# Attention with its sums one unit further behind the scores, and products split into two column tiles

### What is the reference?

```python
q = sigmoid(einsum('bchw,oc->bohw', gn(x), Wq))        # 8 heads of 32 channels
k = sigmoid(einsum('bchw,oc->bohw', gn(x), Wk))
v = einsum('bchw,oc->bohw', gn(x), Wv)
v = v / maximum(norm(v, axis=head channels), 1e-12)
for w in (1, 2, 4):                                    # windows of 28, 14 and 7 pixels
    wk  = box sum of k over the window round each pixel
    wkv = box sum of (k outer v) over the same window
    attn = einsum(q, wkv) / (einsum(q, wk) + 1e-6)
    outs.append(attn)
x = x + einsum('bchw,oc->bohw', concatenate(outs), Wout) + bout
```

### Which lines change?

The sums follow the scores at two, three and four units instead of one, two and three. The queries, keys, values and output products write their result as two tiles of up to 64 output partitions, each with its own matmul, one behind the other in the queue. The rescaled high half of queries and keys and the squares of the values are computed by ScalarE instead of VectorE. A copy of the normalisation columns into a small buffer is left out; they are read in place.

```diff
         def lag(w):
-            return 1 + w
+            return 2 + w
...
             def norm_of(b):
-                dve.tensor_copy(cur[:], gn.cols[:, bass.ds(b, 1), :].rearrange("p b c -> p (b c)")
-                                ).then_inc(k.s_cur, 1)
-                dve.wait_ge(k.s_cur, since(b + 1))
...
             def qk_low(b, j):
                 dve.wait_ge(k.s_qhi, since(NQK * b + j + 1))
-                dve.tensor_scalar(qh[:, i, 0, at], qh[:, i, 1, at], S_UP, None, ALU.mult
-                                  ).then_inc(k.s_qup, 1)
                 dve.wait_ge(k.s_qup, since(NQK * b + j + 1))
...
-            def squares(b, t):
-                dve.wait_ge(k.s_vf, since(NB * b + t + 1))
-                dve.tensor_tensor(sq[:, t % 4], vf[:, t, :], vf[:, t, :], ALU.mult).then_inc(k.s_sq, 1)
...
             def qk_high(b, j):
+                act.activation(qh[:, i, 0, at], qf[:, i % 2, at], ACT.Copy, scale=S_UP).then_inc(k.s_qup, 1)
                 act.activation(qh[:, i, 1, at], qf[:, i % 2, at], ACT.Copy).then_inc(k.s_qhi, 1)
...
+            def v_square(b, t):
+                act.wait_ge(k.s_xlo, since(CT * (b + 1)))
+                act.wait_ge(k.s_n2, since(NB * b + max(0, t - 3)))
+                act.wait_ge(k.s_vf, since(NB * b + t + 1))
+                act.activation(sq[:, t % 4], vf[:, t, :], ACT.Square).then_inc(k.s_sq, 1)
...
+            def side_by_side(bank, m, n, lhs, rhs, start, stop):
+                for i, (a, o) in enumerate(LO_HI):
+                    for c in range(0, m, 64):
+                        d = min(c + 64, m)
+                        mm = pe.matmul(ring[c:d, bank, 0:n], lhs(a)[:, c:d], rhs(o), start=start and i == 0,
+                                       stop=stop and i == 2, skip_group_check=True)
+                return mm
...
             def qk_product(b, j, bank):
-                    mm = three_passes(pe, ring[:, bank, 0:HALF],
+                    mm = side_by_side(bank, 128, HALF,
...
             def v_product(b, t, bank):
-                    mm = three_passes(pe, ring[0:BP, bank, 0:C],
+                    mm = side_by_side(bank, BP, C,
...
             def y_product(b, j, bank):
-                    mm = three_passes(pe, ring[:, bank, 0:QUARTER],
+                    mm = side_by_side(bank, 128, QUARTER,
```

More of the change, by code:

```diff
@@ L1604, in stage_attention @@
         gn = gn_buffers(sb, kept.stats)
-        cur = sb("cur", [128, 2 * CT])
         wqkv = sb("wqkv", [128, 2, CT, 3, C], F16)
@@ L1636, in stage_attention @@
             (s_const, s_w, s_wmax, s_wscale, s_whi, s_wlo, s_gn, s_gmm, s_sqrt, s_so, s_ones, s_x, s_res,
-             s_cur, s_xn, s_xhi, s_xlo, s_qk, s_sig, s_qhi, s_qup, s_qlo, s_qout, s_vps, s_vf,
+             s_xn, s_xhi, s_xlo, s_qk, s_sig, s_qhi, s_qup, s_qlo, s_qout, s_vps, s_vf,
              s_sq, s_n2, s_n1, s_rn, s_vn, s_vhi, s_vlo, s_s, s_hi, s_lo, s_mid, s_smp, s_av0, s_av1, s_av2,
@@ L1641, in stage_attention @@
                 nc, "a",
-                "const w wmax wscale whi wlo gn gmm sqrt so ones x res cur xn xhi xlo qk sig qhi qup qlo "
+                "const w wmax wscale whi wlo gn gmm sqrt so ones x res xn xhi xlo qk sig qhi qup qlo "
                 "qout vps vf sq n2 n1 rn vn vhi vlo s hi lo mid smp av0 av1 av2 raw0 raw1 raw2 num nrm "
@@ L1817, in norm_of @@
             def norm_of(b):
-                dve.tensor_copy(cur[:], gn.cols[:, bass.ds(b, 1), :].rearrange("p b c -> p (b c)")
-                                ).then_inc(k.s_cur, 1)
-                dve.wait_ge(k.s_cur, since(b + 1))
                 dve.wait_ge(k.s_x, since(16 * (b + 1)))
                 for ct in range(CT):
-                    dve.tensor_scalar(xn[:, ct, :], xb[:, 0, ct, :], cur[:, ct:ct + 1],
-                                      cur[:, CT + ct:CT + ct + 1], ALU.subtract, ALU.mult
+                    dve.tensor_scalar(xn[:, ct, :], xb[:, 0, ct, :], gn.cols[:, b, ct:ct + 1],
+                                      gn.cols[:, b, CT + ct:CT + ct + 1], ALU.subtract, ALU.mult
                                       ).then_inc(k.s_xn, 1)
@@ L1933, in image @@
                         qk_low(b + 1, QK_AT.index(u - 1))
-                    if u - 1 in V_AT:
-                        squares(b + 1, V_AT.index(u - 1))
                     if u - 2 in V_AT:
@@ L1948, in _ @@
             for t in range(NB):
-                squares(0, t)
                 length(0, t)
@@ L2075, in image @@
                         qk_high(b + 1, QK_AT.index(u))
+                    if u in V_AT:
+                        v_square(b + 1, V_AT.index(u))
                     if u == VN_AT:
@@ L2086, in _ @@
                 v_copy(0, t, (NQK + t) % RING)
+                v_square(0, t)
             v_root(0)
```

### Where does the old version spend its time?

The page is one execution under the profiler, slowest core; times in us unless marked ns, Lnnn a source line. Parts: engine busy times, 40 slices in busy tenths (PEclk is TensorE's granted clock), DMA queues, the critical chain, the costliest instruction groups (busy, mean ns, idle before and its releaser), DMA issues. The chain is left out here.

```text
span 4930.7 us, 99391 instructions
## 1 busy us (share of the span) xinstructions
PE 4331.9 (88%) x42744; PEld 3230.8 (66%) x42744; DVE 2704.0 (55%) x3987; ACT 2027.3 (41%) x3193; POOL 159.6 (3%) x116
## 2 busy tenths in 40 slices
PE   4499999999999947799999999999995778777776
PEld 2288989889888924466666666667663545554544
DVE  5644444444444256634444444444437888888886
ACT  4634334334334246533333333333324455444453
POOL 0000000000000000000000000000000110110111
PEclk9799999999999978899999999999997999899998
DMA  4222222222222153312213121121203233223231
GB/s 169 83 67 75 70 74 76 70 65 74 85 64 74 35 182 115 100 49 87 63 55 93 54 84 60 61 88 56 88 12 90 78 86 84 69 74 82 80 82 50
DMA packets 158510, 382.49 MB, mean 78 GB/s; under 512 B 37799, under 2 KB 100759, under 8 KB 153933
## 3 DMA queue, kind: packets, MB, share of 16 engines
q1 hardware_dynamic: 158092, 376.50, 25.7%
HBM read 290.39 MB, written 66.18 MB: 72 GB/s over the span
## 5 line engine op out<-in xcount | busy, mean ns | idle before, releaser
L141 PE MATMUL m_ps_y<-weights,m_hh 128*112 128x512 f16 (+1 forms) x6720 | 1354.8, 358 | 21.0 <-DVE m_hh L1405 21.0
L141 PE MATMUL l_ps_h<-l_xo,weights 128*128 128x224 f16 (+1 forms) x13824 | 1197.0, 246 | 0.6 <-ACT l_h L965 0.6
L141 PEld LDWEIGHTS l_ps_h<-l_xo,weights 128*128 128x128 f16 x13824 | 1163.2, 96 | 34.6 <-issue 0.9
L141 PEld LDWEIGHTS m_ps_y<-weights,m_hh 128*112 128x112 f16 x6720 | 838.3, 130 | 453.1 <-DVE m_hh L1405 24.1
L2177 PE MATMUL a_acc<-a_sm,a_v 112*64 112x392 f16 (+7 forms) x6720 | 531.8, 293 | 205.3 <-DVE a_sm L1874 160.9
L2177 PEld LDWEIGHTS a_acc<-a_sm,a_v 112*64 112x64 f16 x6720 | 301.3, 115 | 426.1 <-DVE a_sm L1874 227.9
L1428 DVE TENSOR_TENSOR m_y<-m_ps_y,m_y 112x512 f16<-112x512 f32 x280 | 177.6, 636 | 712.2 <-ACT m_y L1382 712.2
L1382 ACT ACTIVATE m_y<-m_ps_y 112x512 f16<-112x512 f32 x280 | 154.3, 551 | 825.4 <-PE m_ps_y L141 825.4
L2036 ACT ACTIVATE a_sm<-a_ring 112x784 f16<-112x784 f32 (+3 forms) x448 | 310.4, 693 | 353.7 <-PE a_ring L2154 223.9
L1874 DVE SCALAR_TENSOR_TENSOR a_sm<-a_ring,a_sm 112x784 f16<-112x784 f32 (+3 forms) x448 | 359.8, 803 | 144.4 <-ACT a_sm L2036 143.7
L1885 DVE TENSOR_TENSOR a_sm<-a_sm,a_mask 112x1008 f16<-112x1008 f16 (+10 forms) x672 | 416.1, 658 | 0.0
(11 more groups left out here) (175 smaller groups left out, 3989.9 us busy)
## 6 DMA issues: line engine op xcount, KB each, us to landing
l_cm<-pos_d SPq DMA_DIRECT2D x56, 882.0 KB, 6.4
m_cm<-pos_d SPq DMA_DIRECT2D x56, 882.0 KB, 6.2
h_d<-l_h SPq DMA_DIRECT2D x56, 448.0 KB, 3.2
o_h<-h_d SPq DMA_DIRECT2D x56, 448.0 KB, 3.4
m_h<-h_d SPq DMA_DIRECT2D x56, 448.0 KB, 3.9
l_row<-pos_d SPq DMA_DIRECT2D x56, 441.0 KB, 8.0
m_row<-pos_d SPq DMA_DIRECT2D x56, 441.0 KB, 6.7
q_d<-a_qh SPq DMA_DIRECT2D x16, 1176.0 KB, 4.9
```

The source lines that it names most:

```text
L141: mm = pe.matmul(out, lhs(a), rhs(b), start=start and i == 0, stop=stop and i == 2, skip_group_check=True)
```

### How long did it take before?

| | |
|---|---|
| median of 3 runs | 4932.02 us (4930.15 to 4933.45) |
| the profiled execution | 4932.52 us, span 4930.7 us |
| TensorE matmul busy | 4331.9 us (88%) |
| TensorE weight load busy | 3230.8 us (66%) |
| VectorE busy | 2704.0 us (55%) |
| ScalarE busy | 2027.3 us (41%) |

### Did it help?

The edit saved 1.5% of the run time.

The kernel after takes 4859.61 us (4858.25 to 4862.46) against 4932.74 us before: 73 us less, a ratio of 0.9852 with a 95% interval of 0.9835 to 0.9869. It is 1.5% faster, where 2.5% (125 us) was forecast. The time lies 0.4 us inside the slow edge of the stated range, and the slowest of the four runs lies outside it.

What follows compares the result with a forecast made beforehand. No engine is full throughout the attention stage; a loop of waits among TensorE, VectorE and ScalarE leaves the gaps. Gains of 104 + 20 + 6 less about 5 make 125 us, so 4807 us, range 4765 to 4860.

Steps and rivals of the forecast that it cites:

- largest term: Attention stage: one more unit of lag removes three quarters of VectorE's 138.4 us wait for ScalarE's high half, about 104 us.
- the units where TensorE itself is full: Attention stage: the exception where VectorE would still not find its high half ready despite the longer lag.
- TensorE's wait for the low half: Attention stage: TensorE's first sum of a unit waits 150.6 us for VectorE; with more lag this should nearly vanish.
- one loop seen from both ends: Attention stage: TensorE's 150.6 us and VectorE's 138.4 us waits are the same loop, so only VectorE's counts.
- Giving the rescaling and the squares to ScalarE: Attention stage: VectorE loses 16.2 and 22.9 us of work; ScalarE's in-order queue delays some high halves, so half counts, 20 us.
- The split: Products as two tiles: weight loads no longer behind the other tile's stream, a small gain of about 6 us.
- longer drain at the end: End of the attention stage: the added lag lengthens the finish, a loss of about 5 us.
- The strongest way to a slower time: Split products: paired tiles run one after the other, 250.6 us doubles, ending near 5060 us; chance of slower 0.04.

### Why was the prediction right in direction and too high in size?

The measured gain is 73 us: 4859.6 us, where 4807 us was predicted with a range of 4765 to 4860 us. The direction held; the range held by 0.4 us, which is luck as much as sizing, since its largest term was almost three times too large. **The main cause is the longer lag: alone, it made the kernel 37 us faster, because VectorE's wait for ScalarE's high half fell by 37.5 us (143.7 to 106.2 us).** VectorE's other changes in that run cancelled: 9 us less work, 9 us more waiting for output products. VectorE's work on ScalarE gave 18 us alone, the split products 10 us alone; the remaining 8 us come from having them together.

- *The longer lag was to remove three quarters of VectorE's wait, 104 us.* This is the term that was mis-sized: it measured 37 us. The prediction excepted the units where TensorE itself is full, but gave them only a quarter of the wait. They held more than half: 64 of 111 us over six images fell in the 18 units of an image that carry output, query or key products, and the lag alone left 63 us there. In the other units it halved the wait, 47 to 24 us; it also let VectorE wait 7 us longer for output products. That TensorE's work in those units holds the time up was shown by leaving out two of three passes of the products in the kernel after: 67 us faster, 4792.3 us, with VectorE's waits in these units, those for output products included, down from 99 to 49 us and no change in the others. For the rival, that TensorE only stops there for a late operand, no gain was found: normalising the next image one unit earlier cut that stop from 43.7 to 4.5 us and the time stayed at 4857.8 us. As a new wait for emptied banks took up 31 us, that run doesn't price the stop alone. How much of the rest in the query and key units is due to ScalarE, which takes a product's sigmoid ahead of the high half (18 of the 38 us that VectorE waits there), stays open.

- *TensorE's wait for the low half was to vanish nearly.* It did not, though the prediction itself said that the scores would have waited for that low half already. It moved from the sums, which lost it wholly as predicted, to the scores, which wait for the low half of two units before because there are two pairs of score banks: 160.9 us at the sums before, 158.2 us at the scores after. By itself this did not set the time: with the products cut to one pass the scores waited 192.6 us, and that kernel was faster still. So the step that took the two waits for one loop seen from both ends was wrong: TensorE's stayed while VectorE's fell. VectorE's was rightly taken for the size of the loss, but it had to be split by stretch.

- *Giving the rescaling and the squares to ScalarE was to give 20 us, half of what VectorE lost in work.* Alone it gave 18 us: VectorE's busy time fell by 40 us, and its wait for the high half rose by 15 us. On top of the longer lag it gave 25 us.

- *The split was to give about 6 us, less about 5 us for a longer drain at the end.* Alone it gave 10 us, and 12 us on top of the other two parts. The size was near, the reason was not. The three products take 251.4 us after and 250.6 us before, so narrower weight loads saved nothing inside them. What fell is the time at the seam. With the split alone the scores' first weight loads after a product no longer stood idle, 37.6 to 0.2 us, and the first matmul of the scores started 97 ns sooner after the last of a product. That this is the whole of the 10 us is read from the rows and was not tested by itself. The longer drain doesn't show: from unit 26 of the last image to the end it is 98.7 us, and was 100.0 us; from VectorE's last low half to the end it is 43.3 us, and was 42.5 us.

- *The strongest way to a slower time, pairs of tiles that run one after the other and double the 250.6 us, did not come.*

### What carries over to other kernels?

Before sizing the removal of a wait, split the wait by stretch: what stands where another engine is full can stay when the order is loosened, as 63 of 64 us did here. Of two waits in one loop, price the one of the engine that sets the pace; the other engine's may move to the next instruction, or grow, for nothing. Products of full width put between column-tiled ones can be worth splitting to the same width (10 us here), for what happens at the seams rather than in the products.

### What did the runs show of the hardware that was not expected?

- Splitting a 128-wide product into two tiles of up to 64 cost no time, 251.4 against 250.6 us in all: 120.7 us for 1152 pairs of 196 columns against 116.6 us for 1152 whole matmuls, 84.3 against 87.0 us at 392 columns, 46.4 against 47.0 us at 256.
- Each change from a product of full width to column-tiled scores cost TensorE a median of 97 ns that are gone with the split alone: 178 against 81 ns, 259 against 162 ns and 203 against 106 ns from the last start of the product to the first start of the scores, for products of 196, 392 and 256 columns.
- TensorE's matmul busy time fell by 87 us (4331.9 to 4245.3) though no column less was multiplied: with the lag alone it fell by 60 us, with the split alone by 26 us. The sums' group alone went from 531.8 to 476.9 us when its matmuls no longer began with a wait. Most of its 1920 matmuls of 392 columns are recorded with some 330 ns; 323 had over 500 ns before and 143 after. So recorded busy time is not work alone.
- VectorE's low half of queries and keys took 711 ns in the mean before and 557 ns after. Before, 51 of the 64 took some 567 ns and 13 took 1.25 to 1.35 us, each of the 13 beside a running GpSimd multiply. After, with the rescaling just ahead of it moved to ScalarE, all took 552 to 568 ns, also the 14 beside such a multiply. Why only those before were stretched stays open.
